# Scaling the edge messages of a graph layer: the first 50 batches on ScalarE instead of VectorE

### What does this kernel compute?

```python
h = (x @ W).reshape(N, HEADS, HEAD_DIM)          # 4 heads of 64
e = leaky_relu(a_src[src] + a_dst[dst], 0.2)
e = exp(e - segment_max(e, dst)[dst])
alpha = e / segment_sum(e, dst)[dst]
msg = alpha[:, :, None] * h[src]                 # one weight per edge and head
out = segment_sum(msg, dst)
```

### What was edited?

For the 50 batches that go with steps 8 to 32, the multiply of messages moves from VectorE to ScalarE, as 16 activations (`Copy` with a per-partition scale) of 64 columns each, one for every chunk and head. ScalarE then waits for the gather, and its last activation signals that messages and weight columns are there; VectorE signals `s_msg` with the one-hots instead. For the later batches VectorE multiplies as before. `weight_columns` no longer runs two batches ahead, and in the feature steps ScalarE's edge part stands between `norms` and `squares`, not at the end of the step.

```diff
-                A_.copy(gb[u][:, :, D:ACOL], wm[:, m:m + SB * TE, :]).then_inc(s_wc, 1)
+                ins = A_.copy(gb[u][:, :, D:ACOL], wm[:, m:m + SB * TE, :])
+                if b >= early:
+                    ins.then_inc(s_wc, 1)
+
+            def scaled_messages(b):
+
+                u = b % NBUF
+                m = b * SB * TE
+                act.wait_ge(s_gg[u], 16 * SB * TE * (b // NBUF + 1))
+                for k in range(SB * TE):
+                    for h in range(GH):
+                        v = gb[u][:, k, h * GD:(h + 1) * GD]
+                        ins = A_.activation(v, v, ACT.Copy, scale=wm[:, m + k, h:h + 1])
+                ins.then_inc(s_wc, 1)
 
             def edge_columns(step):
                 for b in edges(step):
-                    if b + 2 < NBT:
-                        weight_columns(b + 2)
+                    weight_columns(b)
+                    if b < early:
+                        scaled_messages(b)
...
                 if 0 <= t - 1 < NT:
                     norms(t - 1)
+                if step > S_BULK:
+                    edge_columns(step)
                 if t < NT:
                     squares(t)
...
-                    weight_columns(0)
-                    weight_columns(1)
-                edge_columns(step)
...
-                    V.tensor_tensor(oh[b % OB], under(iota_f[:, :], SB * TE), over(tdl[:, m:m + SB * TE], P), ALU.is_equal)
+                    ins = V.tensor_tensor(oh[b % OB], under(iota_f[:, :], SB * TE), over(tdl[:, m:m + SB * TE], P), ALU.is_equal)
+                    if b < early:
+                        ins.then_inc(s_msg, 1)
                     if b >= 2:
                         accumulate(b - 2, 1)
-                    dve.wait_ge(s_gg[u], 16 * SB * TE * (b // NBUF + 1))
-                    v = gb[u][:, :, 0:D].rearrange("p k (h c) -> p k h c", c=GD)
-                    V.tensor_tensor(v, v, over(wm[:, m:m + SB * TE, 0:GH], GD), ALU.mult).then_inc(s_msg, 1)
+                    if b >= early:
+                        dve.wait_ge(s_gg[u], 16 * SB * TE * (b // NBUF + 1))
+                        v = gb[u][:, :, 0:D].rearrange("p k (h c) -> p k h c", c=GD)
+                        V.tensor_tensor(v, v, over(wm[:, m:m + SB * TE, 0:GH], GD), ALU.mult).then_inc(s_msg, 1)
```

### What did one profiled run look like?

The page is one execution under the profiler, slowest core; times in us unless marked ns, Lnnn a source line. Parts: engine busy times, 40 slices in busy tenths (PEclk is TensorE's granted clock), DMA queues, the critical chain, the costliest instruction groups (busy, mean ns, idle before and its releaser), DMA issues.

```text
span 1486.0 us, 24323 instructions
## 1 busy us (share of the span) xinstructions
PE 1219.2 (82%) x7992; PEld 872.4 (59%) x7993; DVE 903.5 (61%) x1752; ACT 392.8 (26%) x1067; POOL 760.8 (51%) x630
## 2 busy tenths in 40 slices
PE   3789946757778876699999998354899999999995
PEld 2645523435445544445555555244899999999994
DVE  8589879789989987566656555686322333333321
ACT  1300011421111110144343341132233333333331
POOL 1070000888888887777777777550133333333331
PEclk9889967878889888999999999655899999999998
DMA  5535374322222223343333333674022222222223
GB/s 176 203 122 188 140 291 141 118 82 72 68 75 76 71 70 90 103 118 99 114 111 110 112 100 113 273 261 152 22 36 36 36 35 35 35 35 35 38 38 102
DMA packets 67562, 153.61 MB, mean 103 GB/s; under 512 B 12961, under 2 KB 41558, under 8 KB 66262
## 3 DMA queue, kind: packets, MB, share of 16 engines
q0 software_dynamic: 32640, 75.27, 20.6%
q1 hardware_dynamic: 33478, 74.93, 14.3%
q10 hardware_dynamic: 1360, 2.33, 0.4%
HBM read 131.76 MB, written 23.92 MB: 105 GB/s over the span
## 4 chain that ended last, share of the span: by engine, by line
PE 56%; DVE 21%; POOL 10%; issue 6%; DMA 5%; DVEq 1%; ACT 1%; SPq 0%; POOLq 0%; ACTq 0%
PE ps L1531 13%; PE ps L1541 12%; PE ps L1239 11%; POOL arena L845 9%; DVE arena L1797 6%; PE ps L1180 4%; PE ps L1435 2%; PE ps L1447 2%; PE ps L1189 2%; PE ps L1268 1%; DMA arena<-h_d,tables 1%; PE ps L1147 1%; DMA h_d<-arena 1%; DMA acc<-xn_d,tables 1%; PE ps L1393 1%
## 5 line engine op out<-in xcount | busy, mean ns | idle before, releaser
L845 POOL DMA_INDIRECT arena<-h_d,tables x440 | 536.5, 1219 | 134.0 <-issue 128.9
L1239 PE MATMUL ps<-arena 128*128 128x264 f32 x880 | 255.2, 446 | 93.0 <-DVE acc L1806 77.2
L1239 PEld LDWEIGHTS ps<-arena 128*128 128x128 f32 x880 | 186.8, 221 | 154.1 <-issue 88.1
L887 POOL DMA_INDIRECT sum_d<-acc,tables x56 | 89.9, 1605 | 253.6 <-DVE acc L2171 246.0
L1531 PE MATMUL ps<-acc 128*128 128x128 f32 x1792 | 211.4, 277 | 0.0
L1531 PEld LDWEIGHTS ps<-acc 128*128 128x128 f32 x1792 | 206.5, 193 | 0.3
L1541 PE MATMUL ps<-arena,acc 128*128 x896 | 202.5, 379 | 0.0
L1541 PEld LDWEIGHTS ps<-arena,acc 128*128 128x128 f32 x896 | 166.1, 190 | 20.3
L1821 DVE TENSOR_TENSOR arena<-arena 128x1024 f32<-128x1024 f32 x110 | 134.3, 1221 | 67.8 <-DMA arena<-h_d,tables 67.3
L1109 ACT ACTIVATE acc<-ps,b_s 128x128 f32<-128x128 f32 x448 | 127.7, 368 | 120.5 <-PE ps L1531 120.5
L1055 ACT ACTIVATE arena<-ps 128x1024 f32<-128x1024 f32 (+1 forms) x112 | 98.3, 929 | 218.9 <-PE ps L1435 218.9
(11 more groups left out here) (363 smaller groups left out, 1426.4 us busy)
## 6 DMA issues: line engine op xcount, KB each, us to landing
arena<-dl_d SPq DMA_DIRECT2D x22, 640.0 KB, 6.6
arena<-lo_d SPq DMA_DIRECT2D x16, 784.0 KB, 4.5
arena<-h_d,tables POOLq DMA_INDIRECT x440
arena<-in_w SPq DMA_DIRECT2D x4, 1664.0 KB, 12.2
arena<-in_w SPq DMA_DIRECT2D x4, 1632.0 KB, 24.4
arena<-hi_d SPq DMA_DIRECT2D x16, 343.0 KB, 5.1
h_d<-arena SPq DMA_DIRECT2D x25, 128.0 KB, 2.5
sum_d<-res SPq DMA_DIRECT2D x5, 640.0 KB, 6.3
```

The source lines that it names most:

```text
L845: pool.indirect_dma_start(gb[u][:, k, 0:D], None, h_d, bass.IndirectOffsetOnAxis(tsrc[:, j:j + 1], 0)).then_inc(s_gg[u], 16)
L887: pool.indirect_dma_start(sum_d, bass.IndirectOffsetOnAxis(pidx[:, j:j + 1], 0), ys[j % 2], None, compute_op=ALU.add).then_inc(s_fy, 16)
L1239: last = MM(ps[:, 6 + s, 0:ACOL], oh[b % OB][:, m, :], gb[u][:, m, :], start=(k == 0), stop=(k == TE - 1))
```

### How long did it take before?

| | us |
|---|---|
| device time, median of 3 runs (lowest, highest) | 1489.79 (1482.92, 1490.13) |
| the profiled execution: its own time | 1487.99 |
| the profiled execution: its span | 1486.0 |
| PE / DVE / POOL / ACT busy over the span | 1219.2 / 903.5 / 760.8 / 392.8 |
| first gather of source rows starts / last one starts | 266.9 / 936.2 |
| first multiply of messages (L1821) starts | 311.1 |
| busy in 440 gathers (L845), mean of one | 536.5, 1.219 |
| busy in 110 multiplies of messages (L1821), mean of one | 134.3, 1.221 |

### What did the forecast say?

It took GpSimd's gathers, stalled behind VectorE's two-SBUF-input instructions, as the bound, outside a 13.49 us VectorE-TensorE chain. Terms of -11.9, -3.8 and -8.4 us, leaving 1 for weight columns, gave -23 from 1487.99: 1465 us, range 1457 to 1483.

### Did it help?

Run time went down by 1.2%.

| | kernel before | changed kernel |
|---|---|---|
| device time, median (lowest, highest), 4 runs each | 1488.58 (1482.92, 1490.13) | 1469.77 (1466.87, 1475.23) |
| the profiled execution: its own time / its span | 1487.99 / 1486.0 | 1475.23 / 1473.2 |
| PE / DVE / POOL / ACT busy | 1219.2 / 903.5 / 760.8 / 392.8 | 1217.7 / 846.0 / 744.2 / 579.8 |
| first / last gather of source rows starts | 266.9 / 936.19 | 268.46 / 922.67 |

The changed kernel takes 0.988 of the time before (95% interval 0.9847 to 0.9914), 18.8 us less. The forecast was 1465 us with a range of 1457 to 1483, and the measured median lies in it. Where the two profiles differ, both are given.

The account below looks back on a forecast made before the run.

Parts of the forecast that it names:

- What bounds the kernel now: Feature steps: a VectorE-TensorE chain of 13.49 us excludes the multiply; GpSimd's gathers stall behind VectorE instructions with two SBUF inputs.
- The price of an activation: ScalarE: one 64-column activation follows another after 0.24 us, range 0.20 to 0.34; 4.05 us a batch.
- Item 1: Feature steps: VectorE loses 2.3 us of multiplies per step, worth nothing directly; idle before first pairs grows to 3.5 us.
- Item 2: Feature steps: ScalarE gets 8.1 us of messages per step, which just fits; cost 0.
- Item 3: Gathers to 618: 25.7 us of stalls behind the multiply go, those behind pairs stay, the buffer ring takes back 2.
- the stalls do not go: Rival: gathers meet the pairs or one-hots instead; with half of 25.7 us back, gain 10, 1478 us; chance 0.11.
- Item 4: Batches 38 to 49: ScalarE finishes messages at 606.9, stage three begins 11.9 us earlier, gathers keep over 20 us lead.
- Item 5: Stage three, 620 to 893: TensorE's idle 3.8 us, mostly waits for rows, goes; weight columns cost 0 to +1.
- Item 6: Last narrow steps, 893.50 to last multiply: 46.4 us become 38 with rows already there, bounds 31 and 46; about -8.
- Shorter steps: Rival: feature steps shorten too, earlier accumulates shortening the chain; gain 26 to 29, 1459 to 1462 us; chance 0.11.
- Activations at 0.30 to 0.34: Rival: dearer activations on ScalarE delay stage three; gain 13 down to 4, 1475 to 1484 us; chance 0.16.
- ScalarE as the bound: Rival: ScalarE bounds feature steps, kernel slower; 2.5 us other work, break-even pitch near 0.35, 0.37 gives 1508; chance 0.07.

Follow-up runs that it names:

- d1: Changed kernel plus two unused VectorE instructions (twins), both inputs in SBUF, behind the second accumulate in batches 2 to 39; 1469.4 us, 0.9854 of the kernel before.
- d2: Changed kernel plus two unused VectorE instructions (twins), first input in PSUM, behind the second accumulate in batches 2 to 39; 1467.96 us, 0.984 of the kernel before.
- d4: Kernel before with each VectorE multiply of pairs (1920 columns) cut into two of 960, message multiply left on VectorE; 1474.97 us, 0.9892 of the kernel before.
- c1: The changed kernel run again without any edit; median 1468.48 us, 0.990 of the kernel before, its profiled execution 1466.86 us.
- c2: Changed kernel with one activation instead of 16 for each of batches 0 to 49, most messages left unscaled; 1465.41 us, 0.987 of the kernel before.
- f1: Kernel before with only the change's order of the ScalarE stream, messages still multiplied on VectorE; 1487.51 us, 0.9999 of the kernel before.
- f4: Changed kernel with multiplies of pairs cut in two and six more batches in the feature steps; 1459.26 us, 0.982 of the kernel before.
- f3: Changed kernel with 24 activations a batch instead of 16, two of four heads in halves of 32 columns; 1474.63 us, 0.9919 of the kernel before.
- c4: Changed kernel plus two unused VectorE one-hots (twins) a batch, one input in PSUM, ahead of the second accumulate; 1493.03 us, 1.006 of the kernel before.
- c3: Changed kernel plus two unused VectorE one-hots (twins) a batch, both inputs in SBUF, ahead of the second accumulate; 1493.67 us, 1.0062 of the kernel before.

### Why was the prediction right, and where its steps were not?

**What bounds the kernel now: right.** The chain of 13.4 us in the feature steps does not hold VectorE's multiply (d1 and d2: 35 us of other work in its place, no time), and the gathers stand behind VectorE's instructions with two SBUF inputs, the longer the worse (d1 to d4). GpSimd's sum gives the result in both profiles: for c1, first gather 0.5 us earlier, stalls 121.5 - 102.0 = 19.5 us less, last gather 936.19 - 916.04 = 20.1 us earlier, execution 1487.99 - 1466.86 = 21.1 us shorter; for the changed kernel's own profile, first gather 1.6 us later, stalls 15.0 us less, last gather 13.5 us earlier, execution 12.8 us shorter. One test is missing: a single instruction of 1.2 us with two SBUF inputs, and one with an input in PSUM, in exactly the multiply's place. The cause rests on this sum, on d4, and on the rivals that c2, d1, d2 and f1 exclude.

**The price of an activation: right.** 0.239 us against 0.24, and 3.93 us a batch against 4.05. The upper bound of the range (0.336) was needless.

**Item 1, VectorE's time: worth nothing, as forecast; its place wrong.** The idle time was to be 3.5 us before the first pairs. It is 1.30 to 1.46 there in the step shown (38.1 / 19 = 2.0 in the mean, with 14.0 / 19 = 0.7 before, from VectorE's groups of 311 to 565); most of the rest waits before the accumulates, for TensorE's sums, since VectorE reaches them earlier by what it no longer multiplies.

**Item 2, ScalarE: right.** The two batches of the step shown take 437.68 - 429.82 = 7.9 us where 8.1 were allowed, and c2 finds nothing to gain in the steps.

**Item 3, gathers: the size of the stalls that go was right, that of the stalls that stay was not.** From 311 to 620, 26.1 us stood behind the multiply and 1.6 do in c1 (1.8 in the changed kernel's own profile). But those behind the pairs (L1810) grew from 54.7 to 59.3 us (59.5): 38 meetings in each, where the prediction had counted 36 and 51.5 us of stalls. A gather that no longer lags behind a multiply meets the pairs nearer to their start, as at 440.28 in the changed kernel, where it takes 2.58 us. Those behind short instructions grew from 3.4 to 4.6 us (5.5), and those from 620 on, behind multiplies and one-hots, went from 21.4 to 20.4 (24.2). For c1 that is -24.5 + 4.6 + 1.2 - 1.0 = -19.7, where 19.5 are measured. The prediction had named this as its rival *the stalls do not go*, with half of them back; a fifth came back in c1 and two fifths in the changed kernel's own profile. The 2 us for the ring were 0.6.

**Item 4, batches 38 to 49: the place right, the lead wrong.** Squares at 607 forecast, 607.91 and 604.68 measured. That ScalarE is what is late there is true (c2: 5.1 us earlier without it), but "a lead of over 20 us remains" is not: rows of c1, the last gather of batch 38 and of batch 49, and ScalarE's first messages of the same two:

```profile
529.96 0.95 POOL L845 DMA_INDIRECT arena<-h_d,tables  x1 [0.30 <-issue]
...
593.63 0.95 POOL L845 DMA_INDIRECT arena<-h_d,tables  x1 [0.30 <-issue]
...
557.55 2.73 ACT L964 ACTIVATE arena<-arena 128x64 f32<-128x64 f32 x11
...
600.85 3.46 ACT L964 ACTIVATE arena<-arena 128x64 f32<-128x64 f32 x14
```

Batch 38's rows were gathered 557.55 - 530.91 = 26.6 us ahead of their use, batch 49's 600.85 - 594.58 = 6.3 us. Eleven batches are used in 43.3 us, 3.9 each, and gathered in 63.7, 5.8 each (5.1 to 5.2 had been assumed; the pairs still hold some). By batch 55, counted to its one-hots, the lead is 0.3 us, and the gathers bind again from there on. I had set ScalarE's 4.05 us beside the gathers' 5.1 to say which is late, and not taken the one from the other twelve times.

**Item 5, stage three: right in size for c1 only.** From the first squares to the first narrow step it is 274.7 us before, 273.1 after and 271.0 in c1: -1.6 and -3.7 against -3.8. The weight columns cost nothing (f1).

**Item 6, the narrow steps: the term that failed.** -8.4 us from rows that are there already; measured 46.4 to 45.4 us (44.0 in c1), since they are not there: multiplies wait 8.6 us for them after the change, as they waited 8.2 us before. With the rows there they do take 35.3 us (f4), inside the bounds of 31 and 46 and near the 38 taken. The step's price was right and its condition was not met.

**The sum.** For c1 items 4, 5 and 6 are -14.1, -3.7 and -2.4, together -20.2; forecast were -11.9, -3.8 and -8.4. For the profile of the changed kernel they are -10.9, -1.6 and -1.0, together -13.5. So item 6 fell short by 6.0 to 7.4 us, and the earlier start made up for a part of it in c1. Both ways of counting ask for the same thing, since the gathers' sum fixes the last multiply whatever the steps do; the agreement of the two that the prediction leaned on was made by the 38 chosen in item 6, and that part was luck.

**The rivals.** Shorter steps: not in the change as a rule (the step from 421.11 is one, 11.93 us, with its aggregation at full clock), but f3 shows them at 12.53. Activations at 0.30 to 0.34: excluded by 0.239. ScalarE as the bound, with a break-even at 0.35: f3 tries it. Its 32 x 0.339 us per step, the same as a pitch of 0.339, were to be at the limit (32 p + 2.5 = 13.35); the step is 12.53, so that what ScalarE does beside the messages takes 12.53 - 10.86 = 1.7 us of its own and not 2.5, and the kernel still is 0.8% faster than before. The Trainium skill's advice to multiply on VectorE and not on ScalarE (ScalarE: Activation LUTs, Rules for kernel authors) holds per element in this trace, 3.92 against 1.22 us, and it would have cost the gain here, because the engine that pays was neither of the two.

### What carries over to other kernels?

When an engine that feeds the others is never idle, sum its own durations: what lengthens them may be instructions of another engine, and cutting the longest of these in two can give nearly as much as moving another away. Before pricing what comes behind a head start, follow the lead through every stretch in which it is consumed: each rate times its count, until it is used up. To test what an instruction's removal is worth, put other work into exactly its place: 1.2 us a batch ahead of the accumulate cost 1.6% here (1.006 against 0.990), 0.94 us behind it nothing. And when an effect does not show in a sum, look at the single meetings: the 5.1 us that d1's twins cost the gathers are hidden in a sum of 102.7.

### What did the runs show of the hardware that was not expected?

- A gather (0.945 us) that starts during a VectorE instruction with two SBUF inputs ends 0.82 us behind that instruction's end, whatever instruction comes next: 2.57 us for one that met an instruction of 2.15 us, 1.39 to 1.40 beside two of 1.15 us, 1.28 beside one of 0.5 us. In the fourteen traces this holds for 2251 of the 2287 gathers that started with over 0.15 us of such an instruction left. With an input in PSUM there is no loss: none in the 59 gathers that met a twin of c4 or d2, 8.1 us in the 62 that met one of c3 or d1.
- TensorE's granted clock: with one idle gap of 2.7 us in a step of 13.4 the aggregation ran partly at 1.2 GHz in most steps (5.4 us; a granted clock of 0.87 to 0.88 over the step) and at 2.4 GHz in a few (3.9 us at 421.11), with two gaps of 1.8 and 1.5 us it stayed at 1.00 (4.0 us), and an engine that was later made a shorter step. What exactly separates the two cases was not tried.
- ScalarE's activations with 64 columns and a pointer scale follow each other after 0.239 us, with 32 columns a batch of 24 takes 5.42 us: halving the columns of an activation saves 0.026 us of a single one (0.334 to 0.308), so pieces are nearly as dear as wholes.
